# Feed-forward part of a decoder layer: the last two blocks of up stay in SBUF, and the product-maximum stage starts with them

**Trace summary.** The page is one execution under the profiler, slowest core; times in us unless marked ns, Lnnn a source line. Parts: engine busy times, 40 slices in busy tenths (PEclk is TensorE's granted clock), DMA queues, the critical chain, the costliest instruction groups (busy, mean ns, idle before and its releaser), DMA issues. The chain is left out here.

```text
span 4043.2 us, 88974 instructions
## 1 busy us (share of the span) xinstructions
PE 3642.2 (90%) x37648; PEld 2925.5 (72%) x37648; DVE 2678.8 (66%) x4597; ACT 1637.9 (41%) x1937; POOL 759.4 (19%) x599
## 2 busy tenths in 40 slices
PE   6999999999999599999996999999999950299999
PEld 5777777777777477777774888887888840288887
DVE  3777777777767467666776666655666657666666
ACT  3333333333322233333332344435888865433332
POOL 1333333333323111111110000001211200022222
PEclk9999999999999799999997999999999975699999
DMA  2111111111110222222213333335888879755552
GB/s 79 39 39 50 39 39 39 50 39 39 39 39 29 93 62 73 70 69 74 78 59 107 127 149 148 136 130 224 311 306 308 301 311 417 316 206 215 209 206 76
DMA packets 165176, 539.87 MB, mean 134 GB/s; under 512 B 31328, under 2 KB 31328, under 8 KB 136416
## 3 DMA queue, kind: packets, MB, share of 16 engines
q1 hardware_dynamic: 164832, 534.85, 35.9%
HBM read 325.08 MB, written 209.72 MB: 132 GB/s over the span
## 5 line engine op out<-in xcount | busy, mean ns | idle before, releaser
L1901 PE MATMUL dn_acc<-ffn_wd_hi,dn_o_hi 128*128 128x512 f32 x768 | 299.9, 390 | 53.7 <-DVE dn_o_lo L1930 53.7
L1281 PE MATMUL ga_acc<-ffn_xt_hi,ffn_wg_hi 128*128 128x512 f32 x768 | 308.2, 401 | 0.6 <-DVE ffn_wg_lo L1376 0.6
L1528 PE MATMUL up_acc<-ffn_xt_hi,ffn_wu_hi 128*128 128x512 f32 x768 | 300.1, 391 | 6.8 <-PEq L1179 6.8
L522 POOL TENSOR_SCALAR_AFFINE_SELECT a_p_t<-a_p_t 128x1024 f32<-128x1024 f32 x128 | 198.7, 1574 | 558.1 <-ACT a_p_t L448 558.1
L1281 PE MATMUL ga_acc<-ffn_xt_hi,ffn_wg_lo 128*128 128x512 f32 x768 | 302.3, 394 | 0.0
L1281 PE MATMUL ga_acc<-ffn_xt_lo,ffn_wg_hi 128*128 128x512 f32 x768 | 301.4, 392 | 0.0
L1528 PE MATMUL up_acc<-ffn_xt_lo,ffn_wu_hi 128*128 128x512 f32 x768 | 299.8, 390 | 0.0
L1528 PE MATMUL up_acc<-ffn_xt_hi,ffn_wu_lo 128*128 128x512 f32 x768 | 299.8, 390 | 0.0
L1901 PE MATMUL dn_acc<-ffn_wd_lo,dn_o_hi 128*128 128x512 f32 x768 | 299.5, 390 | 0.0
L1901 PE MATMUL dn_acc<-ffn_wd_hi,dn_o_lo 128*128 128x512 f32 x768 | 299.5, 390 | 0.0
L1401 DVE TENSOR_REDUCE ffn_gate_max<-ga_stage 128x1 f32<-128x512 f32 x192 | 131.4, 685 | 214.9 <-ACT ga_stage L1328 214.9
(11 more groups left out here) (271 smaller groups left out, 9527.4 us busy)
## 6 DMA issues: line engine op xcount, KB each, us to landing
gate<-ga_stage SPq DMA_DIRECT2D x48, 1024.0 KB, 3.9
up_g_in<-gate SPq DMA_DIRECT2D x48, 1024.0 KB, 8.1
up<-up_stage SPq DMA_DIRECT2D x48, 1024.0 KB, 3.9
ffn_u_in<-up SPq DMA_DIRECT2D x48, 1024.0 KB, 19.5
ffn_u_in<-up SPq DMA_DIRECT2D x14, 3072.0 KB, 10.9
silu<-up_h_int SPq DMA_DIRECT2D x48, 512.0 KB, 4.9
silu_abs<-up_h_abs SPq DMA_DIRECT2D x48, 512.0 KB, 6.2
pt_h_abs<-silu_abs SPq DMA_DIRECT2D x48, 512.0 KB, 19.6
```

What stands on the lines that cost most here:

```text
L522: nc.gpsimd.affine_select(out=keys, in_=keys, compare_op=ALU.is_ge, fill=0.0, base=(1 - g) * S, pattern=[[0, HG * K], [1, S]], channel_mul ...
L1281: mm = nc.tensor.matmul(acc[:, n % 4, :], w[:, k, j * P:(j + 1) * P], x[:, k, :], start=(k == 0 and m == 0), stop=(k == K - 1 and m == 2))
L1528: mm = nc.tensor.matmul(acc[:, n % 8, :], w[:, k, j * P:(j + 1) * P], x[:, k, :], start=(k == 0 and m == 0), stop=(k == K - 1 and m == 2))
L1901: mm = nc.tensor.matmul(acc[:, n % 4, :], o[:, n % 2, j, :], w[:, j, :], start=(j == 0 and m == 0), stop=(j == J - 1 and m == 2))
```

**Old kernel.**

| | us |
|---|---|
| median of three runs | 4045.0 (4042.78 to 4047.38) |
| profiled execution, own time | 4045.03 |
| its span in the profile | 4043.2 |
| busy TensorE, VectorE, ScalarE, GpSimd (share of span) | 3642.2 (90%), 2678.8 (66%), 1637.9 (41%), 759.4 (19%) |
| load of silu's magnitudes, 0.5 MB, issue to landing (median) | 19.6 |
| store of silu, of silu's magnitudes, issue to landing (median) | 4.9, 6.2 |
| store of up, 1 MB, issue to landing (median) | 3.9 |

**Reference program.**

```python
x = act_qdq(x)                                   # act_qdq: scale = max|x| / 32767 over the whole tensor, round, clip
up = act_qdq(x @ lpbq_dequant(w_up).T)           # [8192 tokens, 1536]
gate = act_qdq(x @ lpbq_dequant(w_gate).T)
sig = fixed_qdq_u16(jax.nn.sigmoid(gate))
gate = act_qdq(gate * sig)                       # "silu" in the kernel
o = act_qdq(gate * up)                           # needs max|gate * up| before anything is rounded
return o @ lpbq_dequant(w_down).T
```

**Change tried.** In the up stage up is written to the two tiles that the later stages use, a ring of six groups, in place of a staging tile of four groups; the magnitudes go to a ring of six groups too, and those of blocks 0, 1 and the last two are not stored to DRAM. To make room, the input of the up stage is single-buffered, and the rounded sigmoid shares its buffer with the rounded silu, so that VectorE waits for the store of silu two groups back before it rounds the sigmoid.

The product-maximum stage takes blocks 13 and 14 first, which are in SBUF, then 2 to 12, 15, 0 and 1. It loads the first third of down's weights, silu of blocks 0 and 1 (1.5 MB each), and the other weights ahead of all else. For blocks 0 and 1 ScalarE forms the magnitudes from silu.

```diff
 def up_stage(...)
+    R = 2 * NG
+    ABS_STORED = [i for i in range(N - R) if ORDER[i // NG] >= 2]
-        xt_int = sb("xt_int", [P, 2, K, TB], I16)
-        stage = sb("stage", [P, 4, 4, TB])
+        xt_int = sb("xt_int", [P, K, TB], I16)
+        s_int = h_int[:, :, :].bitcast(U16)
...
+        def stage(i, j):
+            return u_ring[i // NG % 2][:, 4 * (i % NG) + j, :]
...
             def load_x(b):
-                if b >= 3:
-                    sp.wait_ge(lo_done, b - 2)
+                if b >= 2:
+                    sp.wait_ge(lo_done, b - 1)
...
+                if i in ABS_STORED:
+                    sp.wait_ge(abs_done, i + 1)
+                    sp.dma_start(group(silu_abs, i), h_ring[:, i % R, :].rearrange("p (j t) -> p j t", j=4)).then_inc(a_stored[i % R], 16)
...
             for i in range(N):
-                if i % NG == 1 and 3 <= i // NG + 2 < NBLK:
-                    load_x(i // NG + 2)
...
+                if i % NG == 2 and i // NG + 2 < NBLK:
+                    load_x(i // NG + 2)
...
             def round_h(i):
-                if i >= 2:
-                    act.wait_ge(h_stored[i % 2], i // 2 * 16)
...
                         dve.wait_ge(sig_done, i + 1)
+                        if i >= 2:
+                            dve.wait_ge(h_stored[i % 2], i // 2 * 16)
                         nc.vector.tensor_scalar(s_int[:, i % 2, :], sig[:, i % 2, :], ...)

 def product_top_stage(...)
-    ORDER = [*range(2, NBLK), 0, 1]
+    ORDER = [NBLK - 3, NBLK - 2, *range(2, NBLK - 3), NBLK - 1, 0, 1]
...
-            for i in range(N):
-                if i >= R:
-                    sp.wait_ge(u_ready, i - R + 1)
-                    sp.wait_ge(topped, i - R + 1)
-                sp.dma_start(slot(u_in, i), group(up, i)).then_inc(u_loaded[i % R], 16)
-                sp.dma_start(h_abs[:, i % R, :]..., group(silu_abs, i)).then_inc(h_loaded[i % R], 16)
-                if i in (N // 3, 2 * N // 3):
-                    u = i // (N // 3) - 1
-                    sp.dma_start(h_in[u][:, :, :], silu[u]).then_inc(h_kept[u], 16)
-                if i % 3 == 0 and i // 3 < W:
-                    load_w(i // 3)
+            load_w(0)
+            for u in range(2):
+                sp.dma_start(h_in[u][:, :, :], silu[u]).then_inc(h_kept[u], 16)
+            for r in range(1, w_down.shape[0]):
+                load_w(r)
+            for i in range(R, N):
+                sp.wait_ge(u_ready, i - R + 1)
+                sp.dma_start(slot(u_in, i), group(up, i)).then_inc(u_loaded[i % R], 16)
+                if i < N - R:
+                    sp.wait_ge(topped, i - R + 1)
+                    sp.dma_start(h_abs[:, i % R, :]..., group(silu_abs, i)).then_inc(h_loaded[i % R], 16)
...
+            def absolute(i):
+                u = i // NG - (NBLK - 2)
+                if i % NG == 0:
+                    act.wait_ge(h_kept[u], 16)
+                act.wait_ge(topped, i - R + 1)
+                nc.scalar.activation(h_abs[:, i % R, :]..., h_in[u][:, 4 * (i % NG):4 * (i % NG) + 4, :], ACT.Abs).then_inc(h_ready, 1)
...
                 nc.scalar.activation(wide(u_abs, i), slot(u_in, i), ACT.Abs, scale=ms[:, 3:4]).then_inc(u_ready, 1)
+                if N - R <= i + 1 < N:
+                    absolute(i + 1)
```

More of the change, by code:

```diff
@@ L1409, in _, with up_stage @@
                         low_w(J + b - 1)
-def up_stage(nc, gate, xt_kept, up, silu, silu_abs, wu_hi, wu_lo, xt_hi, xt_lo, xs, ms, gate_top, gate_max, silu_top, up_top, NBLK):
+def up_stage(nc, gate, xt_kept, up, silu, silu_abs, u_ring, h_ring, wu_hi, wu_lo, xt_hi, xt_lo, xs, ms, gate_top, gate_max, silu_top, up_top, NBLK):
     K = D // P
@@ L1426, in sem @@
             return nc.alloc_semaphore("up_" + name)
-        xt_int = sb("xt_int", [P, 2, K, TB], I16)
-        stage = sb("stage", [P, 4, 4, TB])
+        xt_int = sb("xt_int", [P, K, TB], I16)
         g_in, sig = sb("g_in", [P, 2, F]), sb("sig", [P, 2, F])
-        g_int, s_int, h_int = sb("g_int", [P, 2, F], I16), sb("s_int", [P, 2, F], U16), sb("h_int", [P, 2, F], I16)
-        h_abs = sb("h_abs", [P, 2, F], I16)
-        part, total = sb("part", [P, 3]), sb("total", [P, 3])
+        g_int, h_int = sb("g_int", [P, 2, F], I16), sb("h_int", [P, 2, F], I16)
+        s_int = h_int[:, :, :].bitcast(U16)
+        sums = sb("sums", [P, 6])
+        part, total = sums[:, 0:3], sums[:, 3:6]
         peak_g, peak_s = sb("peak_g", [P, 1], I16), sb("peak_s", [P, 1], U16)
-        peak_sig, peak, below = sb("peak_sig", [P, 1]), sb("peak", [P, 1]), sb("below", [P, 1], I32)
+        peaks, below = sb("peaks", [P, 2]), sb("below", [P, 1], I32)
+        peak_sig, peak = peaks[:, 0:1], peaks[:, 1:2]
         acc = ctx.enter_context(nc.psum_tensor("up_acc", [P, 8, TB], F32))
@@ L1442, in up_stage @@
         h_stored = [sem(f"h_stored{u}") for u in range(2)]
-        a_stored = [sem(f"a_stored{u}") for u in range(2)]
+        a_stored = [sem(f"a_stored{s}") for s in range(R)]
         abs_done = sem("abs_done")
-        u_stored = [sem(f"u_stored{s}") for s in range(4)]
+        u_stored = [sem(f"u_stored{s}") for s in range(R)]
         reduced, everywhere, gs_done, hs_done = sem("reduced"), sem("everywhere"), sem("gs_done"), sem("hs_done")
@@ L1461, in load_x @@
             def load_x(b):
-                if b >= 3:
-                    sp.wait_ge(lo_done, b - 2)
-                sp.dma_start(xt_int[:, b % 2, :, :], xt_kept[ORDER[b]]).then_inc(x_loaded[b % 2], 16)
+                if b >= 2:
+                    sp.wait_ge(lo_done, b - 1)
+                sp.dma_start(xt_int[:, :, :], xt_kept[ORDER[b]]).then_inc(x_loaded[b % 2], 16)
             def load_any(b, q):
@@ L1476, in store_h @@
                 sp.dma_start(group(silu, i), flat(h_int, i)).then_inc(h_stored[i % 2], 16)
-                sp.wait_ge(abs_done, i + 1)
-                sp.dma_start(group(silu_abs, i), flat(h_abs, i)).then_inc(a_stored[i % 2], 16)
+                if i in ABS_STORED:
+                    sp.wait_ge(abs_done, i + 1)
+                    sp.dma_start(group(silu_abs, i), h_ring[:, i % R, :].rearrange("p (j t) -> p j t", j=4)).then_inc(a_stored[i % R], 16)
             def store_u(i):
                 sp.wait_ge(topped, 4 * i + 4)
-                sp.dma_start(group(up, i), stage[:, i % 4, :, :]).then_inc(u_stored[i % 4], 16)
+                sp.dma_start(group(up, i), u_ring[i // NG % 2][:, 4 * (i % NG):4 * (i % NG) + 4, :]).then_inc(u_stored[i % R], 16)
             load_x(1)
-            load_x(2)
             sp.wait_ge(below_done, 1)
@@ L1513, in _ @@
                 sp.wait_ge(h_stored[u], 16 * N // 2)
-                sp.wait_ge(a_stored[u], 16 * N // 2)
-            for s in range(4):
-                sp.wait_ge(u_stored[s], 16 * N // 4)
+            for s in range(R):
+                sp.wait_ge(a_stored[s], 16 * sum(i % R == s for i in ABS_STORED))
+                sp.wait_ge(u_stored[s], 16 * N // R)
         @block.tensor
@@ L1537, in high @@
                     act.wait_ge(products, (b - 1) * J)
-                nc.scalar.activation(xt_hi[1 - b % 2][:, :, :], xt_int[:, b % 2, :, :], ACT.Copy).then_inc(hi_done, 1)
+                nc.scalar.activation(xt_hi[1 - b % 2][:, :, :], xt_int[:, :, :], ACT.Copy).then_inc(hi_done, 1)
             def sigmoid(i):
@@ L1550, in round_h @@
                     act.wait_ge(hs_done, 3)
-                if i >= 2:
-                    act.wait_ge(h_stored[i % 2], i // 2 * 16)
                 nc.scalar.activation(h_int[:, i % 2, :], sig[:, i % 2, :], ACT.Copy, scale=ms[:, 2:3]).then_inc(h_rounded, 1)
             def absolute(i):
-                if i >= 2:
-                    act.wait_ge(a_stored[i % 2], i // 2 * 16)
-                nc.scalar.activation(h_abs[:, i % 2, :], sig[:, i % 2, :], ACT.Abs, scale=ms[:, 2:3]).then_inc(abs_done, 1)
+                stored = sum(n % R == i % R for n in ABS_STORED if n < i)
+                if stored:
+                    act.wait_ge(a_stored[i % R], stored * 16)
+                nc.scalar.activation(h_ring[:, i % R, :], sig[:, i % 2, :], ACT.Abs, scale=ms[:, 2:3]).then_inc(abs_done, 1)
             high(1)
@@ L1578, in _ @@
                     act.wait_ge(products, n + 1)
-                    if j == 0 and i >= 4:
-                        act.wait_ge(u_stored[i % 4], i // 4 * 16)
-                    nc.scalar.activation(stage[:, i % 4, j, :], acc[:, n % 8, :], ACT.Copy, scale=xs[:, 1:2]).then_inc(evacuated, 1)
+                    if j == 0 and i >= R:
+                        act.wait_ge(u_stored[i % R], i // R * 16)
+                    nc.scalar.activation(stage(i, j), acc[:, n % 8, :], ACT.Copy, scale=xs[:, 1:2]).then_inc(evacuated, 1)
                     if j == (0 if i else 3):
@@ L1608, in low @@
                 dve.wait_ge(hi_done, b)
-                nc.vector.tensor_tensor(xt_lo[1 - b % 2][:, :, :], xt_int[:, b % 2, :, :], xt_hi[1 - b % 2][:, :, :], ALU.subtract).then_inc(lo_done, 1)
```

(62 more changed lines are left out.)

**After the run.** New time over old: 1.0077, so slower.

| | before | after |
|---|---|---|
| median, us | 4046.19 (4042.78 to 4053.79, 4 runs) | 4076.19 (4067.23 to 4082.11, 4 runs) |
| profiled execution, own time, us | 4045.03 | 4076.48 |
| up stage, us | 537.3 (2759.14 to 3296.45) | 590.1 (2762.36 to 3352.49) |
| product-maximum stage, us | 204.0 (to 3500.4) | 180.0 (to 3532.5) |

The changed kernel is slower: the ratio of its time to the time before is 1.0077, with a 95% interval of 1.0063 to 1.0092. A stage is counted here from VectorE's first reduction in it to its first in the next (the last end: that of the last product). The product-maximum stage became 24.0 us shorter and the up stage 52.8 us longer. The stages ahead of up, which the change does not touch, ended 3.2 us later in this execution, which is within what they differ by between executions (the up stage starts at 2755 to 2768 us in the six traces of this study).

What follows compares the result with a forecast made beforehand. Loads were taken to bound the product-maximum stage, TensorE the up stage; 3448 + 2 + 24 + 2.3 gave 3476 against 3500.4, 24 us less, with the up stage's wait absorbed. Predicted 4020 us, 4012 to 4030.

Steps and rivals of the forecast that it cites:

- the sum: Product-maximum stage: 3448 + 2 + 24 + 2.3 gives its end at 3476 against 3500.4, 24 us less.
- bound by loads at 410 GB/s: Product-maximum stage: DMA engines full, loading 82 MB between 3296.4 and about 3496, or 410 GB/s.
- 12.5 MB less to load: Product-maximum stage: first six groups (9.4 MB) and magnitudes of the last six (3.1 MB) dropped, 69 MB left.
- a start not held back by the first loads: Product-maximum stage: 6.3 MB of weights and silu keep the DMA engines busy until the first product frees a slot.
- a tail of six groups bound by ScalarE's two passes: End of the product-maximum stage: two ScalarE passes of 2.0 us for each group, 24 us in place of 15.
- the pass over the last group with both loads: Product-maximum stage: group 41, the last loading both, is in at about 3448; 2 us are added next.
- the stage would start some 2 us earlier: Product-maximum stage: up's last store no longer queues behind one of magnitudes, so it starts at about 3294.5.
- The step that failed: Up stage: the rounded sigmoid's 1.4 us wait for silu's store would be absorbed, costing the kernel nothing.
- The strongest counter-case of the prediction: Up stage: 1.4 us wait for silu's store reaches TensorE in 46 groups, 64 us, kernel 4085 us; slower 0.04.

**Why the prediction was wrong: a wait that was priced as a delay closed a loop.**

**The main cause.** The kernel became 30 us slower (4046.19 to 4076.19 us) because the rounded sigmoid now shares the rounded silu's buffer. With that one part of the change put into the kernel before, it took 4100.92 us against 4048.66 without it, and its up stage 589.4 us in place of 537.3. With the sigmoid moved out of the shared buffer in the changed kernel, this took 4018.49 us. The shared buffer makes VectorE wait for silu's store of two groups back, and that store is issued by one queue behind up's store of the group before, which waits for VectorE's last maximum of that group. VectorE's work and the store's landing then follow each other in nearly every group, and only one maximum of 0.6 us runs while the store lands. With only the order of these two stores changed, the kernel took 4019.27 us.

**The product-maximum stage: the sum held.** The prediction had it bound by loads at 410 GB/s, 12.5 MB less to load, a start not held back by the first loads, and a tail of six groups bound by ScalarE's two passes, 24 us less in all. The stage took 180.0 us in place of 204.0, where the forecast has 181.5 (3294.5 to 3476). The DMA engines were 0.92 busy in the 11.5 us before the first load of up, and the pass over the last group with both loads began 153.5 us after the stage's start, as forecast. The tail in the kernel after, on ScalarE, with two passes a group and no wait between them:

```profile
3520.82 1.99 ACT L1767 ACTIVATE pt_u_abs<-ffn_u_in,ffn_ms 128x2048 int16<-128x2048 f32 x1
3522.71 1.89 ACT L1758 ACTIVATE ffn_h_ring<-ffn_h_in 128x2048 int16<-128x2048 int16 x1
3524.51 1.98 ACT L1767 ACTIVATE pt_u_abs<-ffn_u_in,ffn_ms 128x2048 int16<-128x2048 f32 x1
```

That is 3.69 us a group, where 4.0 were forecast. The forecast that the stage would start some 2 us earlier, as up's last store no longer queues behind one of magnitudes, shows once the loop is cut: the stage then starts 10.6 us after the start of TensorE's last matmul in place of 12.5. With the loop cut, the kernel took 4018.49 or 4019.27 us against the forecast 4020. That the two agree within 2 us is in part luck: these kernels are 30 and 29 us below the median of 4048.66 us of the kernel before that was run beside them, and the two stages account for 26 and 24.5 of it. The rest lies in stages that the change does not touch, which ended 3.6 and 4.1 us earlier in the two traces.

**The up stage: wrong.** The step that failed is "VectorE is busy for only 62 of 100 us there and TensorE has eight accumulators, so I expect it to be absorbed". Three things were missed in it.

- The delay was measured on the timeline of before: silu's store issued at 3123.02, landed 4.9 us later, 1.4 us after the rounding starts now. But the queue issues that store only after VectorE's last maximum. When VectorE is late the store is late too, so the lateness does not stay 1.4 us. What decides is the length of the loop against TensorE's time. It can be added up from operations of the kernel before: 4.9 us for the landing, 0.4 from up's issue to silu's, 1.23 for the rounding, 2.29 for silu and 3 x 0.6 for the maxima that stand behind the rounding make 10.6 us, against 10.88 us of a group on TensorE. So a plain group just fits; but once a block VectorE has 2.28 us of the low part more inside the loop, and 3 x 10.6 + 2.28 make 34.1 us for a block, against 32.6 on TensorE. The changed kernel's timeline has 10.67 us for a plain group (2999.12 to 3009.79) and 13.65 for the one with the low part and the input's load (3009.79 to 3023.44), where silu's store took 5.7 us to land (3017.72 to 3023.44): 35.0 us for the three. That the low part is what makes the loop too long is read from these sums; no kernel was run with it elsewhere.
- VectorE's 62 busy us of 100 say nothing of such a loop: its idle time is inside it. In the kernel after it was busy for 56 of 100 us, less than before, and with the landing of the stores it set the pace. A block of three groups took 35.6 us (13 intervals between the low parts, 2834.00 to 3296.23) in place of 32.6.
- The accumulators are freed by ScalarE, and TensorE never stood for one of them. TensorE meets VectorE elsewhere: it cannot start a block before the low part of its input is there, and VectorE makes that between the reductions, behind the wait. So the eight accumulators were there and beside the point.

The up stage's 52.8 us add up from the first and the last matmul of the stage, before and after:

```profile
2759.13 0.77 PE L1528 MATMUL up_acc<-ffn_xt_hi,ffn_wu_hi 128*128 128x512 f32 x1 [6.82 <-PEq L1179]
3283.99 0.39 PE L1528 MATMUL up_acc<-ffn_xt_hi,ffn_wu_lo 128*128 128x512 f32 x1
```

```profile
2762.36 0.77 PE L1534 MATMUL up_acc<-ffn_xt_hi,ffn_wu_hi 128*128 128x512 f32 x1 [6.80 <-PEq L1179]
3334.45 0.39 PE L1534 MATMUL up_acc<-ffn_xt_hi,ffn_wu_lo 128*128 128x512 f32 x1
```

From one to the other TensorE took 572.1 us in place of 524.9, 47.2 more. It stood for 31.4 of them, for the low part in 12 blocks. The other 15.8 went into the restarts and into matmuls at the lower clock behind such stalls. The stage's end came 18.0 us after the start of the last matmul in place of 12.5, as VectorE was behind: 5.6 us. That makes 52.8.

The strongest counter-case of the prediction, 1.4 us of waiting in the rounding passed on to TensorE in 46 groups, put the kernel at 4085 us. It named the right wait, but the measured 4076.19 us comes near it partly by luck: VectorE's wait is some 5 us a group and feeds itself, and what reaches TensorE comes at the starts of 12 blocks and not in 46 groups. Being slower was given a chance of 0.04, on the ground of VectorE's busy share and the eight accumulators.

The page "DMA: Bandwidth & Descriptors" of the Trainium skill, in "Anatomy of one DMA — SWDGE (gpsimd) path", says of a DMA issued from GpSimd that its fixed cost of about 2.0 us is mostly the wait for the write to be confirmed; with its rate of 436 GB/s a store of 0.5 MB comes to an estimated 3.2 us alone. The stores here are issued by SyncE, and their traces agree roughly: 2.8 us median where silu's store went out first, and 4.9 us where it went out 0.4 us behind the 1 MB of up. The page "Perfetto Trace Analysis" of the Trainium skill, in "Optimization Strategy", says that the same gap repeated on the engine that should be saturated can mean too few buffers. It holds here one engine further off: the repeated gap was 4.7 us on VectorE, and a further place for the rounded sigmoid took it away.

**What to carry to other kernels.**

When a buffer is shared to save space, write down the new wait and follow it backwards to the engine that now waits. If the DMA it waits for is issued, by queue order, behind something that this engine produces, the wait closes a loop: add up its parts, with the work that comes only once a block, and compare the sum with the time that the stage's limiting engine takes for as much, and do not count the waiting engine's idle share as slack. Before giving up the shared buffer, look at the order of issue: here a swap of two stores took the kernel from 4076.19 to 4019.27 us, with the up stage back from 590.1 to 537.1 us, and a slot of a ring that its own group writes later gave the same without the wait.

**What the runs showed of the hardware.**

Short stalls cost more than their length. In the changed kernel TensorE stood for 2.06 us at a block's start, and its next matmuls ran at the lower clock: the granted clock was 0.51 of full from 3051.8 to 3054.9 us, the lower of the two levels (1.2 GHz), and 1.00 (2.4 GHz) before the stall and from 3055.6 us on, where a 128x512 matmul took 0.39 us:

```profile
3051.79 0.78 PE L1534 MATMUL up_acc<-ffn_xt_hi,ffn_wu_hi 128*128 128x512 f32 x1 [2.06 <-DVE ffn_xt_lo L1614]
3052.36 0.63 PE L1534 MATMUL up_acc<-ffn_xt_lo,ffn_wu_hi 128*128 128x512 f32 x1
```

After the stall of 1.71 us at 3016.79 the next ones were back at 0.39 us. Slow matmuls followed 7 of the 12 stalls. The length of the stall alone does not tell which: one of 1.81 us was followed by them, one of 1.95 us was not, and in the kernel before with the shared buffer alone one of 2.65 us was not. The mean granted clock was 0.95 to 0.98 in the four windows of 100 us from 2800 to 3200 us, where it had been 1.00. Over the stage the 31.4 us of stalls came with 15.8 us of restarts and slower matmuls.
